# Cross attentions through products of weights, and a normalisation divided between two engines

### Which function is being tuned?

```python
# L1x: q, k are RMS-normed per head (gains gq, gk)
q = rmsnorm(heads(xn @ Wq), gq)          # Wq 256 x 2048
k = rmsnorm(heads(ctx @ Wk), gk)         # Wk 128 x 2048
v = heads(ctx @ Wv)                      # Wv 128 x 2048
x = x + merge(softmax(q k^T / sqrt(128)) v) @ Wo      # Wo 2048 x 256

# L3x: no norm of q or k, two query heads share one key/value head
q, k, v = xn @ Wq (16 heads), ctx @ Wk (8 heads), ctx @ Wv (8 heads)
x = x + merge(softmax(mask(q k^T / sqrt(128))) v) @ Wo
```

### Which lines change?

L3x multiplies, for each head, the query and key weights (256 x 128) and the value and output weights (128 x 256) on chip in fp32, splits those products in place of the weights, and uses the context itself as keys and the context in rows (masked) as values; it runs one head per pass with 16 heads, as L1x does. L1x keeps its keys, since they are normed, but projects them with one fp32 product each, and takes the product of value and output weights. `Norm` gives four blocks to each engine, turns both halves of a block together, and in L1x and L3x copies straight from PSUM into the high and low halves. The mask of L3x is loaded ahead of the next stage's weights.

```diff
...
+        def normed(b):
+            nc.vector.tensor_scalar(k.xn[:, b, :], k.x[:, b, :], k.ln_mv[:, b, 0:1], k.ln_rstd[:, b:b + 1],
+                                    ALU.subtract, ALU.mult).then_inc(self.s_xn[1], 1)
         for g in range(2):
             for b in range(4 * g, 4 * g + 4):
                 nc.vector.bn_stats(k.ln_stats[:, b, :], k.x[:, b, :]).then_inc(self.s_stats, 1)
             for b in range(4 * g, 4 * g + 4):
                 dve.wait_ge(self.s_stats, b + 1)
                 nc.vector.bn_aggr(k.ln_mv[:, b, :], k.ln_stats[:, b, :]).then_inc(self.s_mv, 1)
+        normed(3)
         self.scales(dve, 1)
-        for b in (4, 5):
-            nc.vector.tensor_scalar(k.xn[:, b, :], k.x[:, b, :], k.ln_mv[:, b, 0:1], k.ln_rstd[:, b:b + 1],
-                                    ALU.subtract, ALU.mult).then_inc(self.s_xn[1], 1)
+        for b in (4, 5, 7):
+            normed(b)
+        between()
+        if self.halves:
+            for u in range(4):
+                dve.wait_ge(self.s_copied[0], u + 1)
+                nc.vector.tensor_tensor(self.half(u, self.halves[1]), k.ps[u][:, :],
+                                        self.half(u, self.halves[0]).bitcast(F32),
+                                        ALU.subtract).then_inc(self.s_copied[1], 1)
+            return
...
+        def std(g):
             t = slice(4 * g, 4 * g + 4)
             act.wait_ge(self.s_mv, 4 * g + 4)
             nc.scalar.activation(k.ln_std[:, t], k.ln_mv[:, t, 1], ACT.Sqrt, bias=k.c["ln_eps"]).then_inc(self.s_std, 1)
-            act.wait_ge(self.s_nbias, g + 1)
-            for b in mine:
-                nc.scalar.activation(k.xn[:, b, :], k.x[:, b, :], ACT.Identity, bias=k.ln_bias[:, b:b + 1],
-                                     scale=k.ln_rstd[:, b:b + 1]).then_inc(self.s_xn[0], 1)
-        for u in (1, 3):
+        std(0)
+        act.wait_ge(self.s_nbias, 1)
+        for b in self.BY_ACT:
+            if b == 2:
+                std(1)
+            if b == 6:
+                act.wait_ge(self.s_nbias, 2)
+            nc.scalar.activation(k.xn[:, b, :], k.x[:, b, :], ACT.Identity, bias=k.ln_bias[:, b:b + 1],
+                                 scale=k.ln_rstd[:, b:b + 1]).then_inc(self.s_xn[0], 1)
...
+        for h in range(2):
             for j in range(4):
-                b = 4 * (u // 2) + j
-                by_dve = b in (4, 5)
-                if u % 2 == 0:
-                    pe.wait_ge(self.s_xn[by_dve], b - 3 if by_dve else (b + 1 if b < 4 else b - 1))
-                mm = nc.tensor.transpose(k.ps[u][:, j * P:(j + 1) * P], k.xn[:, b, (u % 2) * P:(u % 2 + 1) * P],
-                                         k.ident)
-            mm.then_inc(self.s_xnT, 1)
...
     def clear_sums(self, pe):
         pe.wait_ge(self.s_zero, 1)
         for n in range(4):
-            self.nc.tensor.matmul(self.k.ps[n][:, :], self.zero[:, :], self.k.xnT[:, 0, 0:HALF], start=True,
+            self.nc.tensor.matmul(self.k.ps[n][:, :], self.zero[:, :], self.k.ctxT[:, 0:HALF], start=True,
                                   stop=False, skip_group_check=True)
...
                     if back2:
-                        a.turn_probs(pe, j, j - 2, "")
-                        a.values(pe, j, j - 2, "", lambda b: kv[:, s, b, 1, :])
+                        a.turn_probs(pe, j, j - 2, "", (0,))
+                        tr.free(pe, j, ("m", 0))
+                        pe.wait_ge(s_load[s], i * 16 + 16)
+                        nc.tensor.matmul(tr.bank(("m", 0))[:, 0:C], wvT, wo, start=True, stop=True).then_inc(s_mp, 1)
+                        a.turn_probs(pe, j, j - 2, "", (1,))
+                        a.values(pe, j, j - 2, "", lambda b: rows_ctx[:, b, :])
...
-                        for u in range(4):
-                            tr.free(pe, j, ("kv", u))
-                            for b in (2 * u, 2 * u + 1):
-                                for n, (m, v) in enumerate(THREE):
-                                    mm = nc.tensor.matmul(tr.bank(("kv", u))[:, (b % 2) * C:(b % 2 + 1) * C],
-                                                          (ch, cl)[m][:, b * P:(b + 1) * P], wkv[v],
-                                                          start=(n == 0), stop=(n == 2))
-                            mm.then_inc(s_kv, 1)
+                        pe.wait_ge(s_load[s], i * 16 + 16)
+                        if at == 0:
+                            pe.wait_ge(s_rows, 2)
+                        for h in range(2):
+                            tr.free(pe, j, ("k", h))
+                            for b in range(4):
+                                mm = nc.tensor.matmul(tr.bank(("k", h))[:, b * P:(b + 1) * P],
+                                                      ctxT[:, (4 * h + b) * P:(4 * h + b + 1) * P], wk,
+                                                      start=True, stop=True)
+                            mm.then_inc(s_k, 1)
...
-                        pe.wait_ge(s_wow, j - 1)
-                        a.project(pe, j - 2, (wh[:, s, 4 * P:], wl[:, s, 4 * P:]))
+                        pe.wait_ge(s_ml, j - 1)
+                        a.project(pe, j - 2, (mh[:, :], ml[:, :]))
...
+                        act.wait_ge(s_mp, j - 1)
+                        nc.scalar.activation(mh[:, :], tr.bank(("m", 0))[:, 0:C], ACT.Copy).then_inc(s_mh, 1)
...
+                        dve.wait_ge(s_mh, j - 1)
+                        nc.vector.tensor_tensor(ml[:, :], tr.bank(("m", 0))[:, 0:C], mh[:, :].bitcast(F32),
+                                                ALU.subtract).then_inc(s_ml, 1)
...
-                ln.sync(sp)
                 sp.dma_start(mask8[:, :], k.dram["mask"]).then_inc(s_m, 16)
                 sp.dma_start(maskc8[:, :], k.dram["maskT"]).then_inc(s_m, 16)
-                with sp.Fori(1, H // 2) as i:
+                ln.sync(sp)
+                with sp.Fori(1, H // 2 + 1) as i:
                     for s in range(2):
-                        sp.wait_ge(s_wow, i * 2 + s - 1)
+                        sp.wait_ge(s_mp, i * 2 + s - 1)
...
+                def products(s, bank, loaded):
+                    pe.wait_ge(s_load[s], loaded)
+                    wkT, wvT = slot[s][:, C:KW], slot[s][:, KW:KW + P]
+                    for kc in range(KC):
+                        nc.tensor.matmul(bank[:, kc * P:(kc + 1) * P], slot[s][:, kc * P:(kc + 1) * P], wkT,
+                                         start=True, stop=True)
+                    nc.tensor.matmul(bank[:, C:2 * C], wvT, slot[s][:, KW + P:], start=True,
+                                     stop=True).then_inc(s_mp, 1)
+                products(0, ps[6], 16)
+                for h in range(2):
+                    for b in range(4):
+                        mm = nc.tensor.transpose(ps[4 + h][:, b * P:(b + 1) * P],
+                                                 ctxT[:, (4 * h + b) * P:(4 * h + b + 1) * P], k.ident)
+                    mm.then_inc(s_ctx, 1)
...
+                    now, back, back2 = (at is None or 0 <= at - n < H for n in range(3))
+                    if now:
+                        pe.wait_ge(s_ml, j + 1)
                         for h in range(2):
+                            tr.free(pe, j, ("q", h))
+                            for kc in range(KC):
+                                for n, (m, r) in enumerate(THREE):
+                                    mm = nc.tensor.matmul(tr.bank(("q", h))[:, :],
+                                                          (mh, ml)[m][:, s, kc * P:(kc + 1) * P],
+                                                          (xh, xl)[r][:, kc, h * HALF:(h + 1) * HALF],
+                                                          start=(kc + n == 0), stop=(kc + n == KC + 1))
+                            mm.then_inc(s_q, 1)
+                    if at == 2:
+                        pe.wait_ge(s_kept, 2)
+                    if back2:
+                        a.turn_probs(pe, j, j - 2, "", (0,))
+                    if now or back:
+                        if now:
+                            pe.wait_ge(s_qread, j * 2 + 2)
+                        else:
+                            pe.wait_ge(s_sread, j * 2 - 2)
+                        products(1 - s, ps[7], (i + s) * 16 + 16)
+                    if back2:
+                        a.turn_probs(pe, j, j - 2, "", (1,))
+                        a.values(pe, j, j - 2, "", lambda b: ctxm[:, b, :])
+                    if back:
+                        pe.wait_ge(s_qread, j * 2)
+                        pe.wait_ge(s_ml, j + 2)
+                        a.scores(pe, j, "", 1 - s)
+                    if back2:
+                        a.project(pe, j - 2, (mh[:, s, C:], ml[:, s, C:]))
+                late_passes(pe, H, head)
...
+                    if now or back:
+                        act.wait_ge(s_mp, j + 2)
+                        nc.scalar.activation(mh[:, 1 - s, :], ps[7][:, :], ACT.Copy).then_inc(s_mh, 1)
+                    if back2:
```

(160 more changed lines are left out.)

211 lines of the change are left out of this document (67 added, 144 removed).

### What does the profiler show before the change?

The page is one execution under the profiler, slowest core; times in us unless marked ns, Lnnn a source line. Parts: engine busy times, 40 slices in busy tenths (PEclk is TensorE's granted clock), DMA queues, the critical chain, the costliest instruction groups (busy, mean ns, idle before and its releaser), DMA issues. The chain is left out here.

```text
span 2180.6 us, 39601 instructions
## 1 busy us (share of the span) xinstructions
PE 1848.0 (85%) x14970; PEld 1504.3 (69%) x14970; DVE 1309.3 (60%) x2377; ACT 986.4 (45%) x1970; POOL 598.8 (27%) x620
## 2 busy tenths in 40 slices
PE   7867735789999799999666776999999996999898
PEld 4756623469999678888345664777777784888676
DVE  3575576555555644444555845788888884666532
ACT  2343354346656422222214324666666663444432
POOL 1020010034454533541130012455555543221100
PEclk9989966789999799999877977999999997999999
DMA  2010000010000101100100010010000002000000
GB/s 88 3 80 3 3 26 0 15 73 23 22 29 14 58 30 58 58 0 0 38 12 1 3 47 8 23 30 29 28 27 28 28 21 103 25 25 0 0 1 20
DMA packets 11776, 58.89 MB, mean 27 GB/s; under 512 B 1680, under 2 KB 1808, under 8 KB 9488
## 3 DMA queue, kind: packets, MB, share of 16 engines
q1 hardware_dynamic: 11664, 57.33, 7.6%
HBM read 56.28 MB, written 1.05 MB: 26 GB/s over the span
## 5 line engine op out<-in xcount | busy, mean ns | idle before, releaser
L2310 DVE SCALAR_TENSOR_TENSOR arena<-bank,arena 128x508 f32<-128x508 f32 (+2 forms) x204 | 151.6, 743 | 35.7 <-ACT arena L2306 23.7
L2435 PE MATMUL bank<-L3a_wo,L3a_y_gated 128*128 128x256 f32 x512 | 124.2, 387 | 0.0
L194 PE MATMUL bank<-const,xn 128*128 128x128 f32 x192 | 54.6, 435 | 79.4 <-ACT xn L180 72.8
L2641 DVE TENSOR_TENSOR L3a_decays<-L3a_decays,L3a_cb_masked 128x512 f32<-128x512 f32 x128 | 94.7, 802 | 44.4 <-ACT L3a_decays L2526 44.4
L2458 PE MATMUL bank<-L3a_xnT_high,L3a_w_high 128*128 128x512 f32 x256 | 107.0, 418 | 10.8 <-POOL L3a_w_low L2761 9.3
L2526 ACT ACTIVATE L3a_decays<-bank 128x512 f32<-128x512 f32 x128 | 66.1, 603 | 100.8 <-PE bank L2409 100.8
L1766 PE MATMUL bank<-L1f_xnT_high,L1f_high 128*128 128x512 f32 x256 | 102.1, 399 | 4.9 <-DVE L1f_hidden L1829 4.9
L2435 PEld LDWEIGHTS bank<-L3a_wo,L3a_y_gated 128*128 128x128 f32 x512 | 92.4, 190 | 17.9 <-issue 7.5
L1737 POOL TENSOR_TENSOR L1f_high<-arena,const 128x512 fp32r<-128x512 f32 x48 | 63.3, 1319 | 145.4 <-PE bank L1781 125.0
L194 PEld LDWEIGHTS bank<-const,xn 128*128 128x128 f32 x192 | 35.5, 211 | 97.3 <-ACT xn L180 88.7
L1800 ACT ACTIVATE L1f_silu<-bank 128x512 f32<-128x512 f32 x64 | 38.4, 599 | 140.3 <-PE bank L1766 140.3
(11 more groups left out here) (577 smaller groups left out, 5672.9 us busy)
## 6 DMA issues: line engine op xcount, KB each, us to landing
arena<-in_L3p SPq DMA_DIRECT2D x32, 388.0 KB, 3.0
arena<-in_L1f SPq DMA_DIRECT2D x8, 1536.0 KB, 6.3
arena<-in_L1x SPq DMA_DIRECT2D x16, 384.0 KB, 3.0
arena<-in_L3x SPq DMA_DIRECT2D x8, 640.0 KB, 3.8
arena<-in_L0f SPq DMA_DIRECT2D x1, 4224.0 KB, 14.0
arena<-in_L3f SPq DMA_DIRECT2D x1, 4055.0 KB, 12.8
arena<-in_L2x SPq DMA_DIRECT2D x1, 1989.0 KB, 8.1
arena<-in_L0a SPq DMA_DIRECT2D x1, 1571.0 KB, 9.5
```

The lines of the kernel that those rows point to most:

```text
L194: mm = nc.tensor.transpose(k.ps[u][:, j * P:(j + 1) * P], k.xn[:, b, (u % 2) * P:(u % 2 + 1) * P], k.ident)
L2310: return nc.vector.scalar_tensor_tensor(dst[:, :, d:], psum[:, :, 0:P - d], wcol, dst[:, :, d:], ALU.mult, ALU.add)
L2435: mm = nc.tensor.matmul(ps[g // 2][:, (g % 2) * C:(g % 2 + 1) * C], yg[:, o, g * P:(g + 1) * P], wo[:, o, :], start=False, stop=False, ski ...
L2641: nc.vector.tensor_tensor(d, d, cbm[:, 4 * half:4 * half + 4, :].rearrange("p b t -> p (b t)"), ALU.mult).then_inc(S["dec_ready"], 1)
```

### What were the times without the change?

| | |
|---|---|
| time, median of 3 runs | 2181.3 us (2180.66 to 2181.69) |
| profiled execution: its time, its span | 2182.65 us, 2180.6 us |
| TensorE, VectorE, ScalarE, GpSimd busy | 1848.0, 1309.3, 986.4, 598.8 us |
| granted TensorE clock, mean | 0.92 of full speed |
| L1x: stage begins, first query product, last output product | 449.4, 463.3, 732.1 us |
| L3x: stage begins, last output product | 1811.9, about 2055 us |
| clearing matmuls (line 648) before the loops | 457.91 + 5.76 us in L1x, 1820.51 + 5.42 us in L3x |

### Faster or slower?

The edit saved 2.2% of the run time.

The median fell from 2181.19 us (four runs on that chip) to 2133.23 us (2131.74 to 2140.89, four runs). The ratio is 0.9781, with a 95% interval of 0.9764 to 0.9797: 48.0 us faster, in the range of the prediction (2125 to 2158).

A forecast was written before the change was run, and what follows sets the result against it. The prediction took TensorE to bound both rewritten loops, L1x and L3x. It summed 8 (L1x) + 20 (L3x) + 11 (normalisation) + 2 (clock) = 41 us saved, so 2140 us, range 2125 to 2158.

The forecast's parts named there:

- L1x wins 0.55 us a head, 8 us: L1x loop: 24 split products go, nine fp32 ones come, saving 0.55 us a head over 16 heads, counted as 8 us.
- L3x wins 2.4 us a pair of heads in work, and 20 us in its loop: L3x loop: products removed less weight products added save 2.4 us a pair, 19 us over eight; 20 us counted.
- the chain of one head through VectorE and ScalarE: L3x loop: scores, mask, exponent, probabilities, turning and values take about 12.5 us a head, against 13.4 before.
- The feared 15.8 us a head: L3x rival: next head's products ahead of the scores stretch 13.4 to 15.8 us a head, 2198 us total; slower had chance 0.04.
- the deeper pipeline: L3x loop: running further ahead also saves some of the ends, within the 20 us counted for the loop.
- Earlier TensorE work warms the clock in the two starts, 2 us: L1x and L3x prologues: earlier TensorE work may raise the clock before the clearing matmuls, 2 us.
- Ten stages win 1.2 us each by the new normalisation, 11 us: Normalisation outside L1x and L3x: last copy ends about 1.2 us earlier, 12 us over ten stages, counted as 11.

### Why the prediction came out right, with two terms wrong

The main cause of the measured 48 us is TensorE work taken out of two loops that TensorE bounds; it is worth 23.7 us, about half. Before, TensorE was busy 165.17 of 170 us in the L1x loop and 129.60 of 140 in L3x. With the same amount of idle TensorE work put back into L3x of the changed kernel, that stage took 15.5 us more and the kernel 2149.3 us instead of 2133.2. With it put back into L1x, that stage took 8.2 us more and the kernel 2140.1 us. From the other side, the old L3x loop with 2.27 us less work a pair of heads became 2.12 us a pair faster in its steady part, and 13.5 us in all. The rest of the 48: 9.6 us at the start of L3x, 5.9 from the new order of its loop, 5.2 that the new normalisation won by itself in the kernel before, and 2.2 at the start and in the first passes of L1x. These make 46.6, from medians and from lengths in single traces together, and what is left is within what untouched stages vary.

Point by point:

- *L1x wins 0.55 us a head, 8 us.* Right for the heads: a head went from 16.29 to 15.78 us, the stage won 10.4 us. Putting the work back cost 8.2 us; 0.3 us came at the start. The remaining 1.9 us lie in the first passes, since the last two distances between heads are 10.88 and 8.26 us in both kernels. There, 20 to 28 us into the stage, the granted clock was 0.79 before, and 1.00 in the changed kernel with and without the work put back. An estimate from these is (1.00 - 0.79) x 8 = 1.7 us for the clock; no run separates it from the new order of the passes.
- *L3x wins 2.4 us a pair of heads in work, and 20 us in its loop.* The loop from the first query product to the last output fell by 21.4 us, so the term was right in size, but by luck, as two errors cancel. The work was 4.07 - 2 x 0.97 = 2.13 us a pair. The forecast then took the chain of one head through VectorE and ScalarE, from scores to values, to set 12.5 us a head where 11.77 were measured: the only wait of TensorE left is 0.33 us a head, where the old order waited 2.06 us a pair for VectorE. The feared 15.8 us a head, with the next head's products ahead of the scores, did not occur either. And the deeper pipeline was to save at the ends, where it gave part back: of the 15 distances between heads 13 steady ones won 22.7 us and the last two 1.7, but the first output product comes 3.0 us later. Of the 21.4 us, 15.5 are work and 5.9 the order.
- *Earlier TensorE work warms the clock in the two starts, 2 us.* Here the prediction failed. It looked only at the clock before the clearing products and took nothing to hold the first query product of L3x behind them. In the trace of the kernel before it came 8.26 us later, waiting for GpSimd, which had waited for the mask behind 4 MB of weights and had then to split the query weights. The start shortened by 9.6 us, from 22.17 to 12.57 us. With only the mask load moved ahead, in the old kernel, it shortened by 4.6 us (the stage by 3.5), and VectorE's low halves became the limit. With the mask load put back behind the weights, in the new one, the start did not lengthen at all, and the stage lost 2.8 us in its second head. The other 5.0 us need the weights off GpSimd and the copies straight from PSUM; how they divide between the two wasn't tried. The clock is part of it, 1.7 us: the eight clearing instructions took 5.42 us at a granted clock of 0.68 before and 3.70 us at 1.00 after, but 5.40 us at 0.68 again in another run of the same L3x code, whose start was 14.28 us. In L1x they went from 5.76 to 5.16 us, and the start shortened by 0.3.
- *Ten stages win 1.2 us each by the new normalisation, 11 us.* Too much by half: with the new normalisation alone in the kernel before, the kernel won 5.2 us (3.1 to 7.4). The rows were ready 1.14 us earlier, the last copy only 0.53 us. The term left out the 16 transposes: in L1a, at a granted clock of 0.50 (1.2 GHz), they run for 3.99 us and now end last. It also took an earlier copy for a shorter stage, and that failed too: L0x and L0f stayed within 0.2 us in all five profiled kernels with the new normalisation, though their last copies ended 0.9 and 0.5 us earlier, and L1a was 0.8 to 0.9 us longer, with a granted clock of about 0.53 instead of 0.99 from 8 to 12 us into it. Of the 9.3 us that the ten stages won in the profiled pair, two stages, the first one (2.8 us) and L3a (2.7 us), also moved by 2.0 to 4.9 us in kernels with the old normalisation, so those 5.5 us are not shown to be the change's. L2f is: it won 3.0 to 3.2 us in four of the five profiled kernels with the new normalisation and 0.8 in the fifth, and at most 0.2 in those with the old. Nearly all of that is the clock: from 4 to 12 us into L2f it was 0.71 in the four, and 0.50 in the fifth and in those with the old. What else made the 5.2 us stays open.

So 20 + 8 + 2 + 11 = 41 us were forecast and 48 measured, 7 us apart. The missed wait at the start of L3x, 9.6 us instead of 2 for both starts, is the largest part; the overpriced normalisation hid some of it. That the total came so near is in part luck.

### What carries over to other kernels?

Where one engine is busy nearly all of a loop (here 93 and 97%), price a change by the distance between its starts, and test the price by putting idle work of the same size back. Before pricing the start of a stage, find the first instruction of the loop itself and read its idle time and releaser; a small load queued behind megabytes can hold it through an engine that has nothing to do with the data. When work is shared out more evenly before a serial step, price the serial step too: the gain ends where that step becomes the last. And an earlier start is not yet a shorter stage: read the granted clock of the stretch behind it.

### What did the runs show of the hardware?

- A split fp32r product of 128 columns costs as much as one of 256: 24 of them took 1920.55 - 1917.84 = 2.71 us, 0.113 each, against 0.12 for 256 columns and 0.23 for 512. An unsplit fp32 product costs 0.22 us at 128 columns and 0.43 at 256 (1897.07 - 1896.64). Three split products in place of one fp32 product therefore gain little at 256 columns (0.36 against 0.43 us), and lose at 128 (0.34 against 0.22). The Trainium skill, FP8 and Floating Point Precision, section TensorE Precision Notes, states four passes for true fp32. Set against one fp32r product, the trace comes near that at 256 columns (0.43 against 0.12, 3.6 times) and shows only twice at 128.
- VectorE's subtraction of two SBUF operands and GpSimd's split of weights, which reads SBUF too, excluded each other. With the mask loaded first in the old kernel, GpSimd's split that began at 1816.91 kept its length (1.30 us, 1.28 in the kernel before), and VectorE's subtraction, begun at 1816.95, took 3.40 us instead of 2.29, 1.11 more, where the other had 1.26 left. GpSimd's next one, begun at 1818.14, took 3.54 us instead of 1.47 and ended 1.33 us after that subtraction did, close to its own length. The Trainium skill, SBUF — State Buffer, section "SBUF: two separate sides", calls this an exclusive lock held for the whole instruction, the loser blocked; these rows agree.
- Stages whose instructions were the same in all runs differed: the first stage, with the old normalisation in each case, took 113.6, 108.6 and 109.2 us in three profiled kernels, with a granted clock of 0.57, 0.81 and 1.00 from 36 to 44 us into it. The new L3x code took 215.4 us in one trace and 218.6 in another. A difference of 2 to 5 us between two single traces in such a stage says nothing of the change.
